# Scans of successive images joined, squeezes and gathers issued in twos, and strips entering a blend over two DMA queues

### What is the reference?

```python
compressed = jnp.einsum('bchw,oc->bohw', x, w_comp)            # 256 -> 64 channels
logits = lax.conv_general_dilated(compressed, w_gen, (1, 1), padding='SAME', ...) + b_gen   # 9 planes
kw = jax.nn.softmax(logits, axis=1)
kw = kw.reshape(B, H, W, K, K) * hamming2d
kw = kw / (kw.sum(axis=(-1, -2), keepdims=True) + 1e-08)
xp = jnp.pad(x, ((0, 0), (0, 0), (1, 1), (1, 1)), mode='reflect')
for i in range(K):
    for j in range(K):
        agg = agg + xp[:, :, i:i + H, j:j + W] * kw[:, i * K + j][:, None]
return x + (x - agg)
```

### Which lines change?

Four things are changed at once. (1) In a scan TensorE issues two squeezes, then the gathers of the two quads before, in place of one and one; the copies go to four buffers, and a squeeze waits for the copy that frees its PSUM bank. (2) Where a scan follows a scan, the last gathers, shift, flip, softmax and maps of the first are done inside the first two units of the next, on all engines. (3) Where a blend follows a scan, the first three coefficient strips are issued ahead of the x strips, and the four quarters of an x strip go over two queues, two by SyncE and two by ScalarE, in place of four by SyncE. (4) Where a blend follows a blend, the first four x strips also go over both queues, and SyncE's half waits for the collects of the strip in place of its transposes.

```diff
-QUARTER_ORDER = (0, 2, 1, 3)
 OUT_BANKS = 4
 OUT_BUFS = 3
 RING = 4
+SQUEEZED = 4
...
-    squeezed = [shared[:, h * 2 * W:(h + 1) * 2 * W].rearrange("p (y e w) -> p y e w", y=2, e=WH) for h in range(2)]
+    squeezed = [shared[:, h * 2 * W:(h + 1) * 2 * W].rearrange("p (y e w) -> p y e w", y=2, e=WH) for h in range(SQUEEZED)]
...
+            if after[0] == "blend":
+                for j in range(KW_AHEAD):
+                    first_kw(after[1], j)
             for q in range(SLOTS):
 
                 sp.wait_ge(squeezed_up, 2 * ((img + 1) * TILES - SLOTS + q + 1))
                 if after[0] == "scan":
                     enter_scan(after[1], q)
                 else:
-                    load_quarters(nc.sync, after[1], 0, q, QUARTER_ORDER)
-            if after[0] == "blend":
-                for j in range(KW_AHEAD):
-                    first_kw(after[1], j)
+                    load_quarters(nc.sync, after[1], 0, q, range(QUARTERS // 2))
...
                 elif after[0] == "blend":
-                    sp.wait_ge(turned_up, group(img, s + 1))
-                    load_quarters(nc.sync, after[1], 0, j % SLOTS, QUARTER_ORDER)
+                    sp.wait_ge(collected, COLLECTS_BEFORE + 2 * group(img, s + 1))
+                    load_quarters(nc.sync, after[1], 0, j % SLOTS, range(QUARTERS // 2))
...
+            if img or not isinstance(it, int) or it > 0 or k >= 2:
+                pe.wait_ge(squeeze_copied, img * IMAGE_QUADS + it * QUADS + k - 1)
...
-                        squeezed[k % 2][:, pair, wh, :], gen_sb[:],
+                        squeezed[k % SQUEEZED][:, pair, wh, :], gen_sb[:],
...
-        def unit(img, it, first=False, shifts=True, flips=True):
-
-            for k in range(QUADS):
+        def unit(img, it, gathers=None, shifts=None, flips=None):
+
+            for k in range(0, QUADS, 2):
                 squeeze(img, it, k)
+                squeeze(img, it, k + 1)
                 if flips and k == 2:
-                    flip(img, it - 2)
-                if shifts and k == 5:
-                    shift(img, it - 1)
+                    flip(*flips)
+                if shifts and k == 6:
+                    shift(*shifts)
                 if k:
+                    gather(img, it, k - 2)
                     gather(img, it, k - 1)
-                elif not first:
-                    gather(img, it - 1, QUADS - 1)
-
-        def scan(img, after):
-            if img:
-                pe.wait_ge(lifted, img * BLOCKS)
+                elif gathers:
+                    gather(*gathers, QUADS - 2)
+                    gather(*gathers, QUADS - 1)
+
+        def scan(img, before, after):
             done = blends_before_scan(img)
             if done:
                 pe.wait_ge(banded, group(done, 0) + SPREADS_BEFORE)
                 pe.wait_ge(collected, 2 * group(done, 0) + COLLECTS_BEFORE)
-            unit(img, 0, first=True, shifts=False, flips=False)
-            unit(img, 1, flips=False)
+            if before[0] == "scan":
+                prev = before[1]
+                unit(img, 0, (prev, UNITS - 1), (prev, UNITS - 1), (prev, UNITS - 2))
+                unit(img, 1, (img, 0), (img, 0), (prev, UNITS - 1))
+            else:
+                unit(img, 0)
+                unit(img, 1, (img, 0), (img, 0))
             with pe.Fori(2, UNITS) as it:
-                unit(img, it)
-            gather(img, UNITS - 1, QUADS - 1)
-            flip(img, UNITS - 2)
-            if after[0] == "scan":
-                shift(img, UNITS - 1)
-                flip(img, UNITS - 1)
+                unit(img, it, (img, it - 1), (img, it - 1), (img, it - 2))
+            if after[0] == "blend":
+                gather(img, UNITS - 1, QUADS - 2)
+                gather(img, UNITS - 1, QUADS - 1)
+                flip(img, UNITS - 2)
...
-        def unit(img, it, exps=True, maps=True):
+        def unit(img, it, exps=None, maps=None, strips=None):
             for k in range(QUADS):
                 copy_quad(img, it, k)
                 if maps and k == 3:
-                    map_out(img, it - 2)
+                    map_out(*maps)
+                if strips is not None and k % 2:
+                    act.wait_ge(squeezed_up, 2 * ((img + 1) * TILES - SLOTS + k // 2 + 1))
+                    load_quarters(act, strips, 0, k // 2, range(QUARTERS // 2, QUARTERS))
             if exps:
-                exponent(img, it - 1)
-
-        def scan(img, after):
-            unit(img, 0, exps=False, maps=False)
-            unit(img, 1, maps=False)
-            with act.Fori(2, UNITS) as it:
-                unit(img, it)
-            map_out(img, UNITS - 2)
-            if after[0] == "scan":
-                exponent(img, UNITS - 1)
-                map_out(img, UNITS - 1)
+                exponent(*exps)
+
+        def scan(img, before, after):
+            if before[0] == "scan":
+                prev = before[1]
+                unit(img, 0, (prev, UNITS - 1), (prev, UNITS - 2))
+                unit(img, 1, (img, 0), (prev, UNITS - 1))
+            else:
+                unit(img, 0)
+                unit(img, 1, (img, 0))
+            with act.Fori(2, UNITS - 1) as it:
+                unit(img, it, (img, it - 1), (img, it - 2))
+            unit(img, UNITS - 1, (img, UNITS - 2), (img, UNITS - 3), after[1] if after[0] == "blend" else None)
+            if after[0] == "blend":
+                map_out(img, UNITS - 2)
...
+                elif after[0] == "blend":
+                    act.wait_ge(turned_up, group(img, strip_of(m, j) + 1))
+                    load_quarters(act, after[1], 0, j % SLOTS, range(QUARTERS // 2, QUARTERS))
...
-        def scan(img, after):
-            dve.wait_ge(gathered, 2 * (img * TILES + 2) + 2)
-            lift(0, True)
-            dve.wait_ge(gathered, 2 * (img * TILES + SLOTS) + 2)
-            close_row(img, 1, 1)
+        def first_block(img, it, first=False, finish=None):
+
+            dve.wait_ge(gathered, 2 * (img * TILES + it * SLOTS + 2) + GATHERS_BEFORE)
+            if not first:
+                close_row(img, 2 * it, 0).then_inc(summed, 1)
+            if finish is not None:
+                take_logits(*finish)
+            lift(0, first)
+            if finish is not None:
+                for part in range(6):
+                    softmax(*finish, part)
+
+        def second_block(img, it):
+            dve.wait_ge(gathered, 2 * (img * TILES + (it + 1) * SLOTS) + GATHERS_BEFORE)
+            close_row(img, 2 * it + 1, 1)
             lift(1)
 
-            def first_block(it):
-
-                dve.wait_ge(gathered, 2 * (img * TILES + it * SLOTS + 2) + 2)
-                close_row(img, 2 * it, 0).then_inc(summed, 1)
-                take_logits(img, it - 1)
-                lift(0)
-                for part in range(6):
-                    softmax(img, it - 1, part)
-
-            def second_block(it):
-                dve.wait_ge(gathered, 2 * (img * TILES + (it + 1) * SLOTS) + 2)
-                close_row(img, 2 * it + 1, 1)
-                lift(1)
-
-            with dve.Fori(1, UNITS - 1) as it:
-                first_block(it)
-                second_block(it)
-            first_block(UNITS - 1)
-            second_block(UNITS - 1)
-            take_logits(img, UNITS - 1)
-            if after[0] == "scan":
-                for part in range(6):
-                    softmax(img, UNITS - 1, part)
+        def scan(img, before, after):
+            first_block(img, 0, True, (before[1], UNITS - 1) if before[0] == "scan" else None)
+            second_block(img, 0)
+            with dve.Fori(1, UNITS) as it:
+                first_block(img, it, False, (img, it - 1))
+                second_block(img, it)
+            if after[0] == "blend":
+                take_logits(img, UNITS - 1)
```

More of the change, by code:

```diff
@@ L143, in build @@
     kw = [sb(f"kw_strip{b}", [P, OR, KW_PITCH], bf16) for b in range(KW_BUFS)]
-    shared = sb("shared", [P, RING * GROUP * C])
+    shared = sb("shared", [P, max(RING * GROUP * C, 2 * SQUEEZED * W + WH * UNIT_ROWS * JK)])
     turned = [shared[:, r * GROUP * C:(r + 1) * GROUP * C].rearrange("p (b c) -> p b c", c=C) for r in range(RING)]
@@ L151, in build @@
     gen_sb = sb("gen_sb", [2 * COMP, PAIR_TAPS])
-    squeezed = [shared[:, h * 2 * W:(h + 1) * 2 * W].rearrange("p (y e w) -> p y e w", y=2, e=WH) for h in range(2)]
+    squeezed = [shared[:, h * 2 * W:(h + 1) * 2 * W].rearrange("p (y e w) -> p y e w", y=2, e=WH) for h in range(SQUEEZED)]
     bias_sb = sb("bias_sb", [P, KK])
-    rowsum = shared[:, 4 * W:4 * W + WH * UNIT_ROWS * JK].rearrange("p (e y t) -> p e y t", e=WH, t=JK)
+    rowsum = shared[:, 2 * SQUEEZED * W:2 * SQUEEZED * W + WH * UNIT_ROWS * JK].rearrange("p (e y t) -> p e y t", e=WH, t=JK)
     carry = [sb(f"carry{par}", [P, WH, JK]) for par in range(2)]
@@ L239, in blocks_of @@
         return [ZC] * GROUP if t < GROUPS - 1 else [LAST_COLS]
+    GATHERS_BEFORE = 4
     SPREADS_BEFORE = 2
@@ L259, in schedule @@
```

(44 more changed lines are left out.)

### What does the profiler show before the change?

The page is one execution under the profiler, slowest core; times in us unless marked ns, Lnnn a source line. Parts: engine busy times, 40 slices in busy tenths (PEclk is TensorE's granted clock), DMA queues, the critical chain, the costliest instruction groups (busy, mean ns, idle before and its releaser), DMA issues. The chain is left out here.

```text
span 2478.1 us, 50594 instructions
## 1 busy us (share of the span) xinstructions
PE 2236.3 (90%) x16832; PEld 1806.7 (73%) x16832; DVE 1486.4 (60%) x2651; ACT 1003.8 (41%) x2145; POOL 1254.9 (51%) x1133
## 2 busy tenths in 40 slices
PE   8998999999698899999969889798988988989987
PEld 4554554455498898945559879798888977989987
DVE  1333344234486687714358768686766866877875
ACT  1222222222254455522225545454544544645554
POOL 1001999694077832259208877533977822222322
PEclk9999999999799999999989999899999998999999
DMA  9997999899799999999979999999999999999996
GB/s 389 349 348 291 348 366 376 293 378 362 169 358 367 363 356 391 376 401 364 349 181 363 383 367 339 349 361 326 385 342 353 379 338 311 375 373 362 363 358 270
DMA packets 235540, 859.38 MB, mean 347 GB/s; under 512 B 20416, under 2 KB 29632, under 8 KB 170816
## 3 DMA queue, kind: packets, MB, share of 16 engines
q1 hardware_dynamic: 122816, 437.66, 51.1%
q0 software_dynamic: 40832, 292.04, 30.0%
q10 hardware_dynamic: 71680, 126.90, 16.1%
HBM read 564.49 MB, written 292.03 MB: 346 GB/s over the span
## 5 line engine op out<-in xcount | busy, mean ns | idle before, releaser
L513 PE MATMUL bank<-band,shared 128*128 128x140 f32 x9728 | 1378.0, 293 | 28.4 <-ACT out_rows L608 23.0
L513 PEld LDWEIGHTS bank<-band,shared 128*128 128x128 f32 x9728 | 1255.0, 196 | 33.9 <-issue 20.5
L608 ACT COPY out_rows<-bank 128x420 f32<-128x420 f32 (+1 forms) x1792 | 807.7, 467 | 808.9 <-PE bank L513 651.0
L759 DVE STREAM_TRANSPOSE shared<-x_rows 128x768 f32<-128x768 f32 (+1 forms) x896 | 795.5, 888 | 0.0
L746 DVE TENSOR_TENSOR band<-bank,const_sb 128x420 f32<-128x420 f32 x768 | 443.1, 577 | 421.4 <-PE bank L498 379.1
L928 POOL TENSOR_TENSOR out_rows<-out_rows 128x504 f32<-128x504 f32 x248 | 317.0, 1278 | 589.1 <-ACT out_rows L608 581.4
L404 PE MATMUL bank<-x_rows,comp_sb 128*64 128x512 f32 x2048 | 499.9, 610 | 11.5 <-DMA x_rows<-x 10.9
L498 PE MATMUL bank<-kw_strip,spread_sb 128*128 128x126 bf16 (+3 forms) x2688 | 310.1, 223 | 163.4 <-DMA kw_strip<-coefs 106.9
L571 ACT COPY shared<-bank 128x512 f32<-128x512 f32 x256 | 149.9, 586 | 593.1 <-PE bank L404 586.7
L498 PEld LDWEIGHTS bank<-kw_strip,spread_sb 128*128 128x128 bf16 x2688 | 240.9, 104 | 192.4 <-issue 163.8
L867 POOL TENSOR_TENSOR norm<-norm,const_sb 128x16 f32<-128x16 f32 (+3 forms) x128 | 374.4, 2925 | 7.3
(11 more groups left out here) (49 smaller groups left out, 789.8 us busy)
## 6 DMA issues: line engine op xcount, KB each, us to landing
x_rows<-x SPq DMA_DIRECT2D x256, 1024.0 KB, 8.4
out<-out_rows POOLq DMA_DIRECT2D x120, 2048.0 KB, 14.2
x_rows<-x SPq DMA_DIRECT2D x288, 512.0 KB, 16.8
x_rows<-x ACTq DMA_DIRECT2D x224, 512.0 KB, 13.9
kw_strip<-coefs SPq DMA_DIRECT2D x120, 80.0 KB
planes<-map_rows ACTq DMA_DIRECT2D x96, 96.0 KB, 6.4
out<-out_rows POOLq DMA_DIRECT2D x4, 2304.0 KB, 13.5
out<-out_rows POOLq DMA_DIRECT2D x4, 1792.0 KB, 14.0
```

Of the source, the lines that this page charges most:

```text
L513: last = nc.tensor.matmul(o[:, :, b * ZC:b * ZC + cols], turned[r][:, b, c * P:(c + 1) * P], band[r][:, b, :, 0:cols], start=True, stop=Tr ...
L608: nc.scalar.copy(out_rows[buf][:, c, :, t * GROUP_COLS:t * GROUP_COLS + cols], blend_ps[(2 * (j * GROUPS + t) + c) % OUT_BANKS][:, 0:OR * ...
L759: nc.vector.transpose(turned[(j * GROUPS + t) % RING][:, 0:n].rearrange("p b c -> p (b c)"), bass.AP(x_rows[j % SLOTS], PAD + t * GROUP_CO ...
```

### What were the times without the change?

| what | value |
|---|---|
| median of 3 runs (lowest to highest) | 2478.19 us (2473.51 to 2480.36) |
| the profiled execution's own time / its span | 2479.89 us / 2478.1 us |
| busy in the span: TensorE matmul, VectorE, ScalarE, GpSimd | 90%, 60%, 41%, 51% |
| DMA bytes, mean rate | 859.38 MB, 347 GB/s |
| packet time of the DMA queues (16 engines' span) | 51.1% + 30.0% + 16.1% + 0.4% |
| TensorE's waits, whole span: for the coefficient strips' loads | 106.9 us in 47 waits |
| the same, before the first spread of a blend, put down to "issue" | 54.5 us in 6 waits, longest 18.5 |
| TensorE's waits from 20 to 620 us: for probabilities and for maps | 17.3 us in 4 waits, 2.1 us in 2 waits |
| the same in the whole span: for x tiles in the scans | 10.9 us in 3 waits, longest 9.3 |
| two weight loads of a squeeze, two matmul records apart, start at | 20.74 us and 21.16 us |
| stretch 720 to 1100 us (blend 0): DMA share, rate, PE busy | 1.02, 377 GB/s, 348.91 of 380 us |
| stretch 1260 to 1270 us (entry of blend 1): DMA share, rate, PE busy | 1.07, 243 GB/s, 0.00 us |

### Did it help?

Run time went down by 2.2%.

The kernel after takes 2422.08 us (median of 4 runs, 2419.97 to 2424.13), the kernel before 2478.93 us in the same comparison: ratio 0.9775, 95% interval 0.9757 to 0.9792. That is 57 us faster. I had forecast 93 us, 2385 us, in a range of 2345 to 2425 us.

A forecast was written before the change was run, and what follows sets the result against it. TensorE was taken to bound the scans and DMA the entries, with the blends' steady part unchanged. Pairs 32, joined scans 21, entries 36 and blend after blend 4 sum to 93 us: 2385 us, 8 in 10 between 2345 and 2425 us.

The forecast's parts named there:

- Pairs, price of a pair: In the scans, each pair saves 0.17 us on gathers and another 0.17 us on squeezes: 43 us over 128 pairs.
- The discount to 32 us: Pairs' 43 us in the scans counted as 32 us, since DMA would have to go from 0.93 to about 0.98.
- I expect no new wait on ScalarE's copies: In the scans, four buffers give ScalarE's copies two squeezes of room, so no new wait was expected.
- The DMA engines as the limit: Strongest counter-case: DMA packet time already 97.6% of the span, earlier starts become load waits, 2490 us; slower given 0.03.
- Joined scans: In the two places where a scan follows a scan, TensorE waits 19 us; with clock loss, 21 us saved.
- Entries: At blends 0 and 1, TensorE's 18.5 us idle for coefficient strips nearly vanishes: 18 us each, 36 us for both.
- Two queues at the entries: At entries of blends 0 and 1, x strips arrive at 245 GB/s; two queues, moving 377 in a blend, help end idling.
- Blends 1 to 3: Where a blend follows a blend, perhaps 4 us saved; the blends' steady part was left alone.

### Why was the prediction right in direction and 36 us too bold?

The main cause of the measured 57 us: scans that follow each other without a break (25 us) and coefficient strips loaded ahead of the x strips at the two entries, the stretches from the last squeeze of a scan to the first multiply of the blend behind it (19 us). Another 14 us fell in blends 1 to 3, and most of that is not explained. The paired squeezes and gathers gave nothing net: they save 42 us, cost 46 us in eight new stalls, and lengthen the entries. With squeezes and gathers issued singly again and all else kept, the kernel took 2415.26 us, ratio 0.9741 (0.9712 to 0.9771), against 0.9775 (0.9757 to 0.9792) with the pairs.

The time lies 3 us inside the forecast range, and that has luck in it: blends 1 to 3 gave 10 us more than forecast, for no reason that the forecast had, and without them it would have been outside.

Three names are needed. The shift is TensorE's step that gives VectorE the last of what it needs for the softmax of a unit of 32 rows. The exponential is ScalarE's part in the middle of that softmax. The flip is TensorE's step that takes the finished softmax.

- **Pairs, price of a pair: right.** Forecast 0.34 us for each of 128 pairs, 43 us before a discount for the DMA engines. Measured 0.33 us; a unit takes 23.84 us in place of 25.15 us, 42 us over 32 units. The discount to 32 us was not needed: in like units of scan 0 the DMA share went from 0.91 to 0.96 without an x tile being late, and with the stalls mended every inner unit ran at 23.84 us.

- **"I expect no new wait on ScalarE's copies": this step failed, and it is the bulk of the miss.** I counted buffers, four for the copies, and not what stands ahead of the copies in ScalarE's order. The exponential of a unit stands ahead of the next unit's first copies and waits for VectorE's softmax, which needs the shift. Pairing moved the shift from behind squeeze 5 to behind squeeze 7; after it TensorE has 8.6 us of work until it needs those copies, and had 12.9 us. The exponential starts 6.8 us after the shift in the undisturbed units, and 9.6 to 11.7 us after it in the eight where GpSimd's large operations meet the softmax. Eight times TensorE stood, 2.2 to 4.3 us for a copy, and the eight units were 46 us longer than the same number of undisturbed ones (one of them had a mean granted clock of 0.89), since the squeezes behind the wait ran slower too. Three runs show this. With GpSimd's five long operations cut to 4 columns the kernel took 2388.69 us and the long units nearly vanished. With the exponential alone moved behind two copies it took 2411.24 us: the wait went over to the flip, which needs the same softmax. With the flip moved behind squeeze 5 as well it took 2381.94 us and no inner unit was long. The kernel before had stretched softmaxes too, in one case 12.0 us from shift to exponential, and paid 0.44 us for it.

- **The DMA engines as the limit: did not come.** Packet time of 97.6% of the span was no sign that no time could be won. It is 98.1% of a span that is 57 us shorter, with the same bytes, so the share did not tell how near the limit was.

- **Joined scans: right, a little small.** Forecast 21 us, measured 24.7 us. Where a scan follows a scan, the time for two units was 62.0 and 63.3 us; joined, with single squeezes, it is 50.3 us.

- **Entries: the cause right, the sum mis-sized.** Forecast 18 us for each, because TensorE's waits of 18.5 and 18.1 us for the first coefficient strips should nearly vanish with the coefficients ahead and two queues. Those waits did vanish, but the entries became only 10.1 and 9.1 us shorter, 17.8 us each. The larger part of the difference is again the pairs' later shift, which the forecast for the entries left out: with single squeezes the entries took 12.3 and 11.4 us, so they were 15.6 and 15.5 us shorter than in the kernel before. With pairs the shift and two gathers (2.8 us) stand behind the last squeeze, and the flip waits 4.89 us for the softmax (1.54 us before, 2.81 and 1.97 us with single squeezes). What is left in both is the first band (1.71 us, 0.40 us before).

- **Two queues at the entries: faster loads, no shorter entry.** The forecast counted on them. With the x strips on one queue again the entries stayed at 17.8 us; with the coefficients put back behind the strips too they grew to 31.2 and 24.3 us. So, with one queue, the place of the coefficients did it alone; two queues without that place were not run. The rate itself was forecast nearly right: where both queues had quarter loads under way they moved 349 to 369 GB/s, on one queue 212 to 222 GB/s, and the forecast was 377 GB/s. (The stretch that this number was read from has scan 3 in its last 48 us; 720 to 1050 us, within blend 0, has 371 GB/s.) The Trainium skill says for issuing engines (DMA: Bandwidth & Descriptors, Rules for kernel authors) that spreading DMAs over several of them doesn't help bandwidth, because they run on the same 16 DMA engines. The rows of this case do not agree for loads of 32 partitions each; whether the queues did it or the two quarters that were under way together was not tried.

- **Blends 1 to 3: forecast 4 us, measured 14.3 us, mostly not explained.** The change touches only the borders from blend to blend. The last eighth of a blend and the first quarter of the next, counted by the multiplies, took 298.3 us at the two borders together before and 294.9 us after: 3.4 us, near the forecast. The other 11 us fell where the program is the same. Over the kernels with two queues the borders took 291.0 to 298.8 us, with one queue 300.5 and 302.6 us, which speaks for a few us from the second queue or from the other condition for SyncE's half; they were not separated. The whole of blends 1 to 3 took 1170.7 to 1175.6 us in four kernels with two queues, but 1185.4 us in the one with GpSimd's operations cut short, and 1181.4 and 1187.4 us with one queue (1186.7 us before).

### What carries over to other kernels?

When a change of order makes an engine faster, list for each engine what stands ahead of the thing that the fast engine needs, and count the room from the event that starts that chain; buffers are room only for what is next in line. Take the chain's length from its slowest case in the profile, with the neighbour engine at work, not from its usual one: here 10 to 12 us and not 6.8 us. Ask the same at the end of a stage: here the later shift also lengthened the entries of the blends. A wait that vanishes when one instruction is moved may have gone to the next consumer of the same result, so look for it there before the theory is dropped. When two kernels' load rates are compared, take stretches in which only those loads run.

### What did the runs show of the hardware that I had not expected?

- A VectorE operation with two SBUF operands can be held up by a GpSimd operation until that one ends. The addition of 128x288 takes 0.45 us in scan 0. This one started 0.16 us after a GpSimd operation and ended 0.31 us after its end (timeline of the kernel after):

```profile
349.00 2.51 POOL L919 TENSOR_TENSOR weighed<-coef,pieces 128x1170 f32<-128x1170 f32 x1
349.16 2.66 DVE L660 TENSOR_TENSOR logits<-logits,shared 128x288 f32<-128x288 f32 x1
```

  The additions and the subtraction between SBUF tiles average 1008, 953 and 1095 ns in the scans with GpSimd, against 454, 746 and 757 ns without. The reductions with one operand stay at 753 ns, and the additions from PSUM at 452 ns. The Trainium skill states this as an exclusive lock (SBUF — State Buffer, SBUF: two separate sides): whichever of a VectorE operation with two SBUF inputs and a GpSimd operation that reads SBUF starts first has the shared ports for the whole instruction, and the other one waits. These rows agree, also in which of VectorE's operations are spared. But "for the whole instruction" does not hold for every GpSimd operation here. GpSimd's powers of 128x16 and 128x17 elements take about 3 us and read two SBUF tiles, and two additions run inside one of them at full speed:

```profile
324.01 3.06 POOL L877 TENSOR_TENSOR norm<-norm,const_sb 128x17 f32<-128x17 f32 x1
...
324.48 0.83 DVE L660 TENSOR_TENSOR logits<-logits,shared 128x288 f32<-128x288 f32 x2
```

  In the kernel after, 12 such additions of 128x288 lie wholly inside a power and take 451 to 497 ns. So which GpSimd operation a VectorE operation meets decides, not GpSimd's busy time. Why the powers spare them is not shown.

- A short stand of TensorE costs more than itself. Behind a wait of 3.67 us the 16 records of two squeezes took 6.28 us in place of 3.65 us, at a granted clock of 0.57 (0.89 over the whole unit). The eight long units are 46.4 us over, while the waits that the profile lists in them come to 29.9 us (27.7 and one of 2.2 us).

- Quarter loads (32 partitions each) arrived at 212 to 222 GB/s on one queue (the kernel before, 622 to 630 us, has 214) and at 349 to 369 GB/s where two queues had them under way (the kernel after, 620 to 628 us, has 360), at a DMA share of 1.06 to 1.08 in every case. So a share near 1 says that the engines were occupied, not that they could move no more.

- Two squeezes or two gathers in a row cost 0.16 to 0.17 us less each time than with a change of kind between them: 3.58 us in place of twice 1.87 us, 1.97 us in place of twice 1.07 us.
